# Mixing weights folded into wv before the product with ctx-wo, in a fused attention and expert kernel

## What was changed

The mixing matrix (transposed on TensorE as before) is multiplied with wv, 256 x 256 in four products of 128 columns, and that is multiplied with ctx-wo in four products of 512 columns; before, wv was multiplied with ctx-wo (four products of 512 columns) and the mixing with that (two). wv is transposed by the host. The order on TensorE and ScalarE changes with it; `load_ctx` is not edited.

```diff
-            def copy_ctx_wo(b):
-                for c in range(DC):
-                    act.wait_ge(s_cwo, 2 * b + c + 1)
-                    if b:
-                        act.wait_ge(s_vwo, 2 * b)
-                    nc_act(cwo[:, c, :, :], ps[:, INV + c, :], ACT.Copy).then_inc(s_cwoc, 1)
-
-            def copy_value_wo(b, cs_):
...
+            def copy_mixed_wv(b):
+                act.wait_ge(s_wm, b + 1)
+                if b:
+                    act.wait_ge(s_att, b)
+                nc_act(wm[:, :, :, :], ps[:, ATT + 1, :], ACT.Copy).then_inc(s_wmc, 1)
+
+            def copies_to_attend(b):
+                copy_ctx_wo(b, 0)
+                copy_mix(b)
+                copy_mixed_wv(b)
+                copy_ctx_wo(b, 1)
...
             def inverse(b, cs_=range(DC)):
                 pe.wait_ge(s_cross, 2 * b + 2)
                 if b:
-                    pe.wait_ge(s_mtc, b)
+                    pe.wait_ge(s_cwoc, 2 * b)
...
+            def transpose_mix(b):
 
                 if b + 1 < B:
                     pe.wait_ge(s_prod, 2 * b + 4)
+                pe.wait_ge(s_mix, b + 1)
+                for k in range(DC):
+                    last = nc.tensor.transpose(ps[:, ATT, k * P:(k + 1) * P], mix[:, k, :], ident)
+                last.then_inc(s_mt, 1)
+
+            def mixed_wv(b):
+
+                pe.wait_ge(s_mtc, b + 1)
+                for d in range(DC):
+                    for c in range(DC):
+                        last = mm(ps[:, ATT + 1, (d * DC + c) * P:(d * DC + c + 1) * P], wv_s[:, c, d * P:(d + 1) * P],
+                                  mixt[:, c, :], start=True, stop=True)
+                last.then_inc(s_wm, 1)
+
+            def attend(b, d):
+
+                pe.wait_ge(s_wmc, b + 1)
+                pe.wait_ge(s_cwoc, 2 * b + d + 1)
                 for c in range(DC):
...
+                    last = mm(ps[:, ATT + c, :], wm[:, d, c, :], cwo[:, d, :, :].rearrange("p a n -> p (a n)"),
+                              start=(d == 0), stop=(d == DC - 1))
+                if d == DC - 1:
+                    last.then_inc(s_att, 1)
...
                 if b:
                     transpose_xhat(b - 1)
-                ctx_wo(b)
+                ctx_wo(b, 0)
+                transpose_mix(b)
                 if b:
                     logits(b - 1)
-                value_wo(b)
+                    mixed_wv(b)
+                    ctx_wo(b, 1)
+                else:
+                    ctx_wo(b, 1, (0,))
+                    mixed_wv(b)
+                    ctx_wo(b, 1, (1,))
+                attend(b, 0)
                 if b:
                     prefix(b - 1)
-                attend(b)
+                attend(b, 1)
...
+    laid["L0_xattn_wv"] = laid["L0_xattn_wv"].T
```

More of the change, by code:

```diff
@@ L152, in xattn_ffn_kernel @@
         cwo = place("ctx_wo", [P, DC, 2, D])
-        vwo = place("value_wo", [P, DC, 2, D])
+        wm = place("mixed_wv", [P, DC, DC, P])
+        at[0] += DC * D * 4
         mixt = place("mix_t", [P, DC, P])
@@ L228, in xattn_ffn_kernel @@
             ("inverse_ready", "even_copied", "corr_ready", "neg_max_ready", "exp6_ready", "mix_ready")]
-        s_cwo, s_cwoc, s_vwo, s_vwoc, s_mt, s_mtc, s_att, s_x1 = [sem(n) for n in
-            ("ctx_wo_ready", "ctx_wo_copied", "value_wo_ready", "value_wo_copied", "mix_transposed", "mix_t_copied",
+        s_cwo, s_cwoc, s_wm, s_wmc, s_mt, s_mtc, s_att, s_x1 = [sem(n) for n in
+            ("ctx_wo_ready", "ctx_wo_copied", "mixed_wv_ready", "mixed_wv_copied", "mix_transposed", "mix_t_copied",
              "att_ready", "x1_ready")]
@@ L550, in exp_top, with copy_ctx_wo @@
                 last.then_inc(s_exp6, 1)
-            def copy_ctx_wo(b):
-                for c in range(DC):
-                    act.wait_ge(s_cwo, 2 * b + c + 1)
-                    if b:
-                        act.wait_ge(s_vwo, 2 * b)
-                    nc_act(cwo[:, c, :, :], ps[:, INV + c, :], ACT.Copy).then_inc(s_cwoc, 1)
-            def copy_value_wo(b, cs_):
[L560 to L564, removed]
+            def copy_ctx_wo(b, c):
+                act.wait_ge(s_cwo, 2 * b + c + 1)
+                if b:
+                    act.wait_ge(s_att, b)
+                nc_act(cwo[:, c, :, :], ps[:, INV + c, :], ACT.Copy).then_inc(s_cwoc, 1)
             def copy_mix(b):
                 act.wait_ge(s_mt, b + 1)
-                nc_act(mixt[:, :, :], ps[:, INV, 0:D], ACT.Copy).then_inc(s_mtc, 1)
+                if b:
+                    act.wait_ge(s_wm, b)
+                nc_act(mixt[:, :, :], ps[:, ATT, 0:D], ACT.Copy).then_inc(s_mtc, 1)
+            def copy_mixed_wv(b):
+                act.wait_ge(s_wm, b + 1)
+                if b:
+                    act.wait_ge(s_att, b)
+                nc_act(wm[:, :, :, :], ps[:, ATT + 1, :], ACT.Copy).then_inc(s_wmc, 1)
[4 more added lines that the diff above has]
+                copy_ctx_wo(b, 1)
             def norm_x1(b):
@@ L659, in _ @@
                     split_w2(4 * b)
-                    copy_ctx_wo(b)
+                    copies_to_attend(b)
                     act.wait_ge(s_w1, 16 * E)
@@ L675, in _ @@
                 if b < B - 1:
-                    copy_ctx_wo(b)
+                    copies_to_attend(b)
                 split_w2(4 * b + 1)
-                copy_value_wo(b, (0,))
-                copy_mix(b)
-                copy_value_wo(b, (1,))
                 if b + 2 < B:
@@ L1204, in inverse, with ctx_wo @@
                     last.then_inc(s_inv, 1)
-            def ctx_wo(b):
+            def ctx_wo(b, c, halves=range(2)):
                 pe.wait_ge(s_corr, 2 * b + 2)
[L1209 to L1214, removed]
+                for half in halves:
+                    for k in range(2):
+                        last = mm(ps[:, INV + c, half * D:(half + 1) * D],
+                                  cs[:, b % 2, 2 * half + k, c * P:(c + 1) * P], wo_s[:, k, :],
+                                  start=(k == 0), stop=(k == 1))
+                if half == 1:
@@ L1215, in ctx_wo @@
                     last.then_inc(s_cwo, 1)
-            def value_wo(b):
+            def transpose_mix(b):
                 if b + 1 < B:
                     pe.wait_ge(s_prod, 2 * b + 4)
-                for c in range(DC):
[L1222 to L1240, removed]
+                pe.wait_ge(s_mix, b + 1)
+                for k in range(DC):
+                    last = nc.tensor.transpose(ps[:, ATT, k * P:(k + 1) * P], mix[:, k, :], ident)
@@ L1282, in unmoved @@
                 else:
-                    pe.wait_ge(s_mtc, B)
+                    pe.wait_ge(s_cwoc, 2 * B)
                 dst = ps[:, CB[e // 2], (e % 2) * D:(e % 2 + 1) * D]
```

## What the kernel has to compute

```python
Q, K, V = (t @ w).reshape(B, L, H, Dh).transpose(0, 2, 3, 1)   # x, ctx, ctx with wq, wk, wv
corr = irfft(rfft(Q) * conj(rfft(K)))
top_vals, top_idx = top_k(corr, 6);  w = softmax(top_vals)
for i in range(6):
    out += w[..., i] * V rolled within Dh by top_idx[..., i]
x = x + out.transpose(0, 2, 1, 3).reshape(B, L, D) @ wo
x = x + ffn(layernorm(x))      # 4 experts, top 2, 256 -> 1024 -> 256, gelu
```

## Baseline

| | before |
|---|---|
| median of 3 runs | 383.79 us (383.74 to 384.29) |
| profiled execution: its time, its span | 385.25 us, 383.3 us |
| TensorE matmul busy | 348.8 us (91%) |
| VectorE, ScalarE, GpSimd busy | 255.0, 217.9, 174.9 us |
| chain that ended last, share of TensorE | 77% |
| mean granted TensorE clock | 0.969 |

### One profiled run, no edit

The page is one execution under the profiler, slowest core; times in us unless marked ns, Lnnn a source line. Parts: engine busy times, 40 slices in busy tenths (PEclk is TensorE's granted clock), DMA queues, the critical chain, the costliest instruction groups (busy, mean ns, idle before and its releaser), DMA issues.

```text
span 383.3 us, 8188 instructions
## 1 busy us (share of the span) xinstructions
PE 348.8 (91%) x2463; PEld 325.0 (85%) x2464; DVE 255.0 (67%) x651; ACT 217.9 (57%) x438; POOL 174.9 (46%) x220
## 2 busy tenths in 40 slices
PE   7899999999899799576999999999999999998770
PEld 7788698688597699576999999999999999998660
DVE  4556689598798879589465655666656666577540
ACT  1533647536346394936666786666866668746320
POOL 3480712827547683175553345532355323553431
PEclk9999999999999899969899999999999999999896
DMA  8961354346234622024622233212322213311200
GB/s 276 391 211 54 105 192 164 112 165 194 84 110 141 206 73 84 30 98 102 131 52 27 44 55 55 42 27 39 55 50 42 31 24 41 43 20 22 25 4 0
DMA packets 25819, 34.69 MB, mean 91 GB/s; under 512 B 2976, under 2 KB 22336, under 8 KB 25792
## 3 DMA queue, kind: packets, MB, share of 16 engines
q0 software_dynamic: 7664, 12.67, 16.1%
q1 hardware_dynamic: 13776, 17.48, 14.1%
q10 hardware_dynamic: 4352, 4.20, 3.8%
HBM read 22.17 MB, written 12.56 MB: 91 GB/s over the span
## 4 chain that ended last, share of the span: by engine, by line
PE 77%; issue 6%; POOL 4%; DVE 4%; DMA 4%; ACT 2%; SPq 0%; POOLq 0%; DVEq 0%; ACTq 0%
PE banks L1377 9%; PE banks L1378 9%; PE banks L1379 9%; PE banks L1361 8%; PE banks L1362 8%; PE banks L1363 8%; PE banks L1189 7%; PE banks L1164 3%; PE banks L1212 3%; PE banks L1337 2%; PE banks L1358 2%; PE banks L1359 2%; POOL rows_by_expert L414 1%; DMA ctx_ring<-in_ctx 1%; PE banks L1202 1%
## 5 line engine op out<-in xcount | busy, mean ns | idle before, releaser
L995 DVE TENSOR_TENSOR hidden_lo<-hidden,hidden_hi 128x512 fp32r<-128x512 f32 (+1 forms) x76 | 50.4, 674 | 50.8 <-ACT hidden_hi L620 50.8
L1361 PE MATMUL banks<-xhat_hi,w1hi 128*128 128x256 f32 x256 | 75.1, 293 | 9.9 <-issue 9.9
L1377 PE MATMUL banks<-w2hi,hidden_hi 128*128 x280 | 78.8, 281 | 1.2 <-DVE hidden_lo L995 1.2
L1378 PE MATMUL banks<-w2lo,hidden_hi 128*128 x280 | 79.2, 283 | 0.0
L1379 PE MATMUL banks<-w2hi,hidden_lo 128*128 x280 | 79.2, 283 | 0.0
L463 POOL TENSOR_TENSOR y_gated<-y_shifted,gates_tile 128x256 f32<-128x256 f32 x35 | 30.8, 880 | 96.0 <-DVE y_shifted L1012 92.5
L1362 PE MATMUL banks<-xhat_lo,w1hi 128*128 128x256 f32 x256 | 73.8, 288 | 0.0
L1363 PE MATMUL banks<-xhat_hi,w1lo 128*128 128x256 f32 x256 | 73.6, 288 | 0.0
L472 POOL DMA_INDIRECT out<-y_gated,tokens_tile x35 | 57.0, 1627 | 15.9 <-issue 15.9
L633 ACT ACTIVATE hidden<-banks,b_tile 128x256 f32<-128x256 f32 x128 | 53.3, 467 | 15.9 <-PE banks L1363 15.9
L1361 PEld LDWEIGHTS banks<-xhat_hi,w1hi 128*128 128x128 f32 x256 | 50.4, 197 | 10.3 <-issue 10.3
(11 more groups left out here) (216 smaller groups left out, 665.2 us busy)
## 6 DMA issues: line engine op xcount, KB each, us to landing
rows_in<-rows_by_expert SPq DMA_DIRECT2D x16, 261.0 KB, 3.6
w1raw<-in_L_ffn_w POOLq DMA_DIRECT2D x4, 1024.0 KB, 6.1
w_stage<-in_L_ffn_w ACTq DMA_DIRECT2D x16, 256.0 KB, 3.2
x_ring<-in_x SPq DMA_DIRECT2D x4, 512.0 KB, 5.6
ctx_ring<-in_ctx SPq DMA_DIRECT2D x4, 512.0 KB, 4.6
residual_ring<-in_x SPq DMA_DIRECT2D x4, 512.0 KB, 7.5
out<-residual_ring SPq DMA_DIRECT2D x4, 512.0 KB, 2.6
rows_by_expert<-blank_row SPq DMA_DIRECT2D x6, 261.0 KB, 4.3
```

What stands on the lines that cost most here:

```text
L995: v.tensor_tensor(hlo[:, r, two, 0:n], hs[:, two, 0:n], hhi[:, r, two, 0:n].bitcast(F32), ALU.subtract).then_inc(s_hlo, 1)
L1361: mm(dst, w1hi[:, r, c, w], xhi[:, r, c, :], start=(c == 0), stop=False)
L1377: mm(dst, hh, whi, start=(h == 0), stop=False)
L1378: mm(dst, hh, wlo, start=False, stop=False)
```

## Expected

TensorE was taken as nearly always busy and setting the time, except at the fourth batch's ctx load, which has no slack. 2.7 + 1.4 - 1.1 = 3.0 us more gave 386.6 us, range 384.4 to 388.4 us.

## Timing with the edit

New time over old: 1.022, so slower.

| | before | after |
|---|---|---|
| median (range) | 383.77 us (383.74 to 384.29, 4 runs) | 391.82 us (390.49 to 395.20, 4 runs) |
| ratio, 95% interval | | 1.022 (1.0151 to 1.0289) |
| profiled execution: time, span | 385.25, 383.3 us | 395.20, 393.3 us |
| mean granted TensorE clock | 0.969 | 0.945 |
| TensorE, ScalarE busy | 348.8, 217.9 us | 354.5, 216.3 us |

The change made the kernel 8.05 us slower; 386.6 us was forecast, with 388.4 us as the upper end. They are starts read from the timelines of both profiles. Three slow executions (two of the kernel before, of 1215.66 and 895.56 us, and one of the last experiment's kernel, of 575.09 us) are in none of the medians and ratios of this document.

What follows compares the result with a forecast made beforehand.

Steps and rivals of the forecast that it cites:

- The load starts about 2.7 us later, and the transform with it.: Fourth batch's ctx load: second half of ctx-wo moves back 2.8 us, plus 0.4 us of waits, less 0.5 us gained.
- 0.5 us gained in the first batch: First batch: about 0.5 us of TensorE's 0.85 us saving, since mix transposes now wait for VectorE's products.
- 0.4 us of waits: Second batch, ahead of ctx-wo's second half: some 0.4 us of waits beside 2.8 us of work moved ahead.
- The same here costs 1.4 us more: Fourth batch's transform: after about 4 us idle, a 0.50 clock for 2.7 us costs 1.4 us more.
- The third batch gives back about 1.1 us.: Third batch: second half of attend starts sooner, giving back about 1.1 us.
- The fourth batch's saving falls into the wait for the first tile's rows.: Fourth batch, ahead of the first expert tile: TensorE's saving there disappears into an existing wait.
- 0.85 us less a batch: TensorE, each batch: products fall from 5.2 to 4.3 us, 0.85 us less.
- the low clock in the narrow stretch: Transposes, logits and 128-column products: experiments' rival to late ctx loads as the main cost; no chance given.
- ScalarE's order in the last batch: Last batch's copies and w1 split: experiments' rival, ScalarE's new order as the cost; 1 to 1.5 us forecast, no chance given.

Runs made afterwards that it cites:

- the last experiment's kernel: Changed kernel with own memory, ctx loads on time and a quarter of ctx-wo ahead of the transposes, plus the last batch's first w1 split moved up: 384.04 us, ratio 0.9988.

## Afterwards

### Why the time rose by 8 us and not by 3

**The main cause is the late load of ctx.** The ring has two slots, so the load of a batch waits until both halves of the ctx-wo product of two batches earlier are done, and the change moved the second half behind the mix transposes, the logits and the mixed weights. The changed kernel with memory of their own for the two later ctx, so that their loads started 1.8 and 1.6 us sooner than before the change, and with every engine's order and arithmetic as changed, took 384.56 us beside 383.96 us (ratio 1.0017, 0.9994 to 1.004). The other way round, the kernel before with nothing but these two loads made 1.97 and 6.17 us late took 391.24 us beside 384.56 us, 6.7 us more. The changed kernel had lost 8.05 us.

The forecast named this mechanism and the direction, and was off in its sizes. Its terms (2.7 us for the load, 1.4 us for the clock, less 1.1 us) make 3.0 us and with 383.79 us a time of 386.8 us; it was put at 386.6 us. Term by term:

- **"The load starts about 2.7 us later, and the transform with it."** This is the step that failed. The fourth batch's load started 7.17 us later (67.58 to 74.75 us) and the transform 6.70 us later (77.14 to 83.84 us). Two things were missing. First, the third batch's ctx waits by the same rule: its load went from 42.10 to 43.96 us, TensorE waited 1.3 us for VectorE's fold of it, and the second batch's stage began 1.5 us later, where I had counted 0.5 us gained in the first batch: 2.0 us. (The first batch gained 0.2 us: the work behind it began at 47.23 us, against 47.41 us before.) In the kernel before with the loads made late, the third batch's load was as late but landed in 3.29 us instead of 4.21 us, and the second batch's stage began only 0.7 us later; so about half of the 1.5 us was the slower landing. I had read the rule for the one load that stood on the chain of waits, and not applied it to the load whose slack the change could use up. Second, from the transposes of the normalised rows to the load it took 10.21 us instead of 4.57 us (64.54 to 74.75 us, against 63.01 to 67.58 us), 5.64 us more and not 3.2. Most of the difference is the clock, which fell to 0.5 in that very stretch: mixed weights and the half of ctx-wo took 1.62 and 2.78 us, together 4.40 us, where the same work took 0.98 and 1.73 us at full clock, 1.7 us less. The transposes took 0.44 us instead of 0.22 us and the logits 1.92 us instead of 1.70 us with the clock still at 1.00, and the wait for VectorE's products was 0.6 us where 0.4 us of waits had been counted.
- **"The same here costs 1.4 us more"** (the low clock behind the idle stretch). Right in size: TensorE stood idle 3.6 us, and from the transform's start to the projection it took 8.74 us instead of 7.07 us, 1.67 us more. The Trainium skill, "TensorE: Matmul & The Clock Gate", section "HAM oscillation — how this bites in real kernels", describes this for a kernel that waits for its loads: after a wait of some microseconds the next group of matmuls starts cold, at half clock. The traces agree, with 0.52 behind the 3.6 us of idle time here and 0.50 behind 4.98 us in the kernel whose loads alone were late.
- **"The third batch gives back about 1.1 us."** It took 0.5 us more (8.37 us late at its start, 8.87 us at its residual). The clock had fallen to 0.50 in it too (104.9 to 106.8 us). In the changed kernel with own memory for the two later ctx, where the clock stayed at 1.00 in this batch, it gave back just 1.1 us (from 1.72 to 0.61 us late against the kernel before).
- **"The fourth batch's saving falls into the wait for the first tile's rows."** The saving did, but the stage got a cost: ScalarE now stands in the copies of the mixed weights and of the last ctx-wo half before it splits the first expert's w1 (120.24 us before, 132.50 us after, 12.3 us later where its exponentials ahead of these copies were 8.9 us later), and VectorE's path to the first tile's input hangs on that. The tile's transposes started 8.30 us late, the first up product 9.86 us late. With that split moved up, 1.5 us came back in a kernel whose loads were on time.
- **"0.85 us less a batch" on TensorE.** At full clock four 128-column products took 0.98 us (68.83 to 69.81 us) against 0.88 us forecast, so the arithmetic is nearly what was forecast. But no kernel with it came out faster clear of noise. With the loads on time and a quarter of ctx-wo ahead of the transposes, the time was 385.53 us (ratio 1.005, 1.0026 to 1.0074), although the clock was 1.00 through all four batches of its profiled execution, the fastest of ten (383.87 us). There GpSimd's fold of the fourth ctx began right behind GpSimd's other work and ended 0.8 us later than before the change, so that TensorE waited 1.4 us for it (0.3 us before), and it waited 1.3 us for VectorE's choice of experts (1.0 us before). Why the median of this kernel is above the one before is not shown.

Of the rivals, the low clock in the narrow stretch (transposes, 4-column logits and 128-column products) is real and has its part, 1.7 us of the 7.2 us by which the load was late. With the loads on time the clock still fell in the second batch (0.51), and the kernel was level with the one before; but it stayed at 1.00 in the third and the fourth, so what the low clock of those two costs the changed kernel was not taken apart from the loads. That late loads alone, in a kernel with the order and the arithmetic of before, cost 6.7 us leaves some 1.4 us for all the rest, if the parts add up. ScalarE's order in the last batch is a cost of about 1.5 us, measured in a kernel whose loads were on time.

The place of the second half of ctx-wo is not free to choose either. With the new arithmetic but both halves of ctx-wo ahead of the transposes, as before the change, the kernel took 389.32 us beside 384.56 us, although the ctx loads waited for nothing that had not stood ahead of them before. TensorE then stood idle for ScalarE's copies of the mix and of the mixed weights (1.26 and 0.69 us in the first batch, 3.27 and 0.69 us in the fourth), and the clock was 0.58 and 0.50 behind those waits. The order of the change hides these copies.

How early the load starts matters too. With own memory and the fourth batch's ctx loaded at 60.5 us, as early as it could be, the changed kernel took 388.22 us beside 384.56 us: the early transfer stood beside the load of w2 (issued at 60.83 us, landed 6.67 us later), ScalarE waited 4.54 us for that (2.20 us in the kernel before), and TensorE 2.27 us for ScalarE, with a clock of 0.5 to 0.7 behind it. The Trainium skill, "DMA: Bandwidth & Descriptors", section "Issuing engines are not separate DMA queues", says that transfers from different engines run on the same 16 DMA engines and interleave. The two queues here, SyncE's and ScalarE's, fit that, and moving the load to 66.0 us made the wait 2.41 us.

What stays open is how the parts divide in the other three timed executions, whose spans were 388.7 to 390.9 us at a mean clock of 0.957 to 0.962 (the profiled one: 393.3 us, 0.945); only the longest has a profile.

### What to carry to other kernels

Before an operation is moved back on its engine, look for everything that counts on its end, above all loads into a ring slot that it frees; apply that to every load of the ring, not only to the one on the chain of waits. A saving on the busiest engine is worth only what the next wait leaves of it: here the 0.85 us a batch met waits for GpSimd and VectorE. And price a narrow stretch behind a wait at either clock, since rows read at full clock did not hold in three of the four batches here.

### What the runs showed of the chip that was not expected

The clock fell without a long idle time. In the second batch of the changed kernel TensorE waited 0.62 us, did two transposes and sixteen 4-column passes of the logits, and the granted clock was 0.55 and 0.50 in the 3.2 us behind them. With wide work in place of that wait, the same transposes, logits and 128-column products ran at 1.00 in the second, third and fourth batch. The wait alone does not decide: the first batch of the changed kernel, which has no logits, waited 0.47 us and stayed at 1.00, the third batch of the kernel with own memory and loads on time waited 0.52 us ahead of the same stretch and stayed at 1.00, and the fourth batch of the changed kernel had only a wait of 0.33 us for the normalised rows and fell to 0.56. The Trainium skill, "TensorE: Matmul & The Clock Gate", section "A second HAM failure mode: psum-queue depth-cycling", tells of a bf16 kernel whose clock goes down and up because TensorE is idle briefly, and often, between groups of matmuls. These traces agree only in that no long idle time was needed: here it was one short wait ahead of narrow float32 work. What tells the cases apart was not tried.
